# A recommendation tower on one core: x0 and x0R laid out by DMA instead of by TensorE transposes

### What is the reference?

```python
e = jnp.stack([tbl_0[ids[:, 0]], ..., tbl_38[ids[:, 38]]], axis=1)      # 1024 x 39 x 16
x0 = xk = e
for W in (f0, f1, f2):                   # 39*39 x 128, 128*39 x 128, 128*39 x 128
    z = jnp.einsum('bfd,bgd->bfgd', x0, xk).reshape(b, f * g, d)
    xk = jnp.einsum('bpd,pm->bmd', z, W)
    outs.append(xk)
z = jnp.sum(jnp.concatenate(outs, axis=1), axis=-1)
h = jnp.concatenate([z, dense_ctx], axis=1)
h = jnp.maximum(h @ W_top1 + b_top1, 0.0)
h = jnp.maximum(h @ W_top2 + b_top2, 0.0)
y = h @ W_top3
```

### Which lines change?

Gathered rows go from `emb` to `x0_twice` straight, each 16-wide row as one run of 64 bytes; a group is stored in two DMAs of 1,248 runs, one for each copy, and the columns of a group are now ordered by sample, then column of the embedding. ScalarE copies `emb` to `emb_df` with its two inner dimensions swapped and stores it to `x0_rows`; `x0R` is loaded from there by SyncE in two halves. All transposes of x0 and x0R and their evacuations are gone, and the tile `emb` is free when the eight stores and the copy are done. SyncE issues the eight stores and then the ids at its third group's place. The low part of the second filter is formed in 13 pieces, and layer 1 of the first group waits for the first filter's split alone. The diff is cut to its core; the removed helpers are in the listing above.

```diff
@@ -93,20 +93,23 @@
-    LAG, TR_LAG = 1, 1
+    LAG, COPY_LAG = 1, 1
     CONTRACT_AT = ((2, 8, 14, 20), (56, 62, 68, 74), (82, 88, 94, 100), (122, 128, 134, 140))
-    X0R_SECOND_AT, X0T_AT, X0R_FIRST_AT = 11, (86, 92, 98, 104), 150
+    X0R_COPY_AT = 84
+    HALVES = 2
     L3_FIELDS = 4
     L3_AT = tuple(26 + 2 * i for i in range(-(-F // L3_FIELDS)))
     TOP1_AT, TOP2_AT, TOP3_AT = (50, 51, 53, 54), (61, 63), 70
     DIAG_AT = ((22, 25, 28, 31), (75, 76, 77, 79), (101, 102, 104, 105), (142, 144, 147, 149))
-    STORE_AT = (106, 107, 109, 111)
     GATHERS_FROM = 10
     PER_UNIT = 3
+    FIELDS_A_SPLIT = 3
+    SPLITS = 1 + F // FIELDS_A_SPLIT
     x0_twice = nc.dram_tensor("x0_twice", [CHUNKS, GRP, 2 * F, N], fp32).ap()
+    x0_rows = nc.dram_tensor("x0_rows", [CHUNKS, P, D, F], fp32).ap()
     f0_fg = nc.dram_tensor("f0_fg", [F, 2 * F, M], fp32).ap()
     f0_gf = nc.dram_tensor("f0_gf", [F, 2 * F, M], fp32).ap()
...
@@ -339,19 +334,62 @@
                 load_pair_a(c, g)
                 load_pair_b(c, g, len(PARTS) - 1)
+            def store_x0(c, g):
+                base = (c * GRP + g) * (2 * F * N)
+                for copy in range(2):
+                    sp.dma_start(AP(tensor=x0_twice.tensor, offset=value(base + copy * (F * N)),
+                                    ap=[[D, P // GRP], [N, F], [1, D]]),
+                                 emb[P // GRP * g:P // GRP * (g + 1), :, :]).then_inc(x0_stored[g][copy], 16)
+            def load_x0R(c, h):
+                first = isinstance(c, int) and c == 0
+                done = 2 * (2 * (c - 1) + h + 1)
+                sums, scales, diags = (0, 0, 0) if first else (
+                    worked_out(sp, each * done) for each in (SUMS * UG, ACTS * UG, J))
+                base = value(c * (P * D * F) + h * (U // HALVES * J * D * F))
+                stored = worked_out(sp, 16 * (c + 1))
+                sp.wait_ge(rows_stored, stored)
+                if not first:
+                    sp.wait_ge(summed, sums)
+                    sp.wait_ge(scaled, scales)
+                    sp.wait_ge(diag_ready, diags)
+                units = slice(U // HALVES * h, U // HALVES * (h + 1))
+                sp.dma_start(x0R[:, units, 0:F],
+                             AP(tensor=x0_rows.tensor, offset=base,
+                                ap=[[F, P], [J * D * F, U // HALVES], [1, F]])).then_inc(x0R_in[h], 16)
+            sp.wait_ge(gathered, 16 * F)
+            store_x0(0, 0)
             load_ids(1)
             load_pair_a(0, 0)
             for part in range(len(PARTS)):
                 load_pair_b(0, 0, part)
+            load_x0R(0, 0)
+            for g in range(1, GRP):
+                store_x0(0, g)
+            load_x0R(0, 1)
             load_pairs(0, 1)
             def body(c):
                 for g in range(GRP):
-                    if g == GRP - 1 and has_second_next(c):
-                        load_ids(c + 2)
+                    if g == GRP - 2 and not (isinstance(c, int) and c == LASTC):
+                        sp.wait_ge(gathered, value(16 * F * (c + 2)))
+                        for of in range(GRP):
+                            store_x0(c + 1, of)
+                        if has_second_next(c):
+                            load_ids(c + 2)
+                    if g == 0 and not (isinstance(c, int) and c == 0):
+                        load_x0R(c, 1)
                     two_on = after(*after(c, g))
                     if not (isinstance(two_on[0], int) and two_on[0] >= CHUNKS):
                         load_pairs(*two_on)
+                    if g == GRP - 2 and not (isinstance(c, int) and c == LASTC):
+                        load_x0R(c + 1, 0)
             chunks(sp, body, None)
...
@@ -369,7 +407,10 @@
                 pool.wait_ge(ids_in, value(16 * (c + 1)))
                 if not (isinstance(c, int) and c == 0):
-                    pool.wait_ge(tr_ready, value(tr_x0T(c - 1, GRP - 1) + 1))
+                    for g in range(GRP):
+                        for copy in range(2):
+                            pool.wait_ge(x0_stored[g][copy], value(16 * c))
+                    pool.wait_ge(emb_copied, value(c))
             def gather(fields):
                 for f in fields:
...
@@ -427,7 +468,7 @@
             dve.memset(x0R[:, :, F:FB], 1.0).then_inc(ones_set, 1)
             dve.wait_ge(ident_ready, 2)
-            dve.reduce_sum(own_sample[:], ident[:].rearrange("p (d j) -> p j d", j=J), AX.X).then_inc(setup_done, 1)
+            dve.reduce_sum(own_sample[:], ident[:].rearrange("p (j d) -> p j d", d=D), AX.X).then_inc(setup_done, 1)
             dve.reduce_sum(own_shift[:], ident[0:R1, 0:R1].rearrange("p (f k) -> p k f", k=KK),
                            AX.X).then_inc(setup_done, 1)
             dve.wait_ge(setup_done, 2)
...
@@ -444,10 +485,14 @@
                               ALU.mult).then_inc(setup_done, 1)
             dve.wait_ge(setup_done, 6)
-            for n, (low, whole, high) in enumerate(((w1_low, f0_sb, w1_high), (w2_low, f1_sb, w2_high))):
-                dve.wait_ge(weights_high, n + 1)
-                dve.tensor_tensor(low[:], whole, high[:].bitcast(fp32), ALU.subtract).then_inc(weights_split, 1)
+            dve.wait_ge(weights_high, 1)
+            dve.tensor_tensor(w1_low[:], f0_sb, w1_high[:].bitcast(fp32), ALU.subtract).then_inc(weights_split, 1)
+            dve.wait_ge(weights_high, 2)
+            for f in range(0, F, FIELDS_A_SPLIT):
+                fields = slice(f, f + FIELDS_A_SPLIT)
+                dve.tensor_tensor(w2_low[:, fields, :], f1_sb[:, fields, :], w2_high[:, fields, :].bitcast(fp32),
+                                  ALU.subtract).then_inc(weights_split, 1)
             def form(c, g, t):
...
@@ -479,7 +524,7 @@
                                   ALU.subtract).then_inc(x1_low_ready, 1)
                 dve.reduce_sum(r1_part[:, UG * g:UG * (g + 1), :],
-                               p_x1[:].rearrange("p (u d j) -> p u j d", d=D, j=J), AX.X).then_inc(parts_ready, 1)
+                               p_x1[:].rearrange("p (u j d) -> p u j d", d=D, j=J), AX.X).then_inc(parts_ready, 1)
             def r1_out(c):
...
@@ -502,7 +547,7 @@
                     wait(dve, joined, JOINS * (n - 1))
                     if g % 2 == 0 and u == 0:
-                        dve.wait_ge(tr_evac, value(tr_x0R(c, g // 2) + 1))
+                        dve.wait_ge(x0R_in[g // 2], value(16 * (c + 1)))
                 for f in range(BF * b, min(BF * (b + 1), F)):
                     i = f % BF
                     at = BF * BY_DVE.index(b) + i
...
@@ -541,36 +586,19 @@
         @block.scalar
...
+            def rows_copy(c):
+                act.wait_ge(gathered, value(16 * F * (c + 1)))
+                if not (isinstance(c, int) and c == 0):
+                    act.wait_ge(rows_stored, value(16 * c))
+                act.activation(emb_df[:].rearrange("p d f -> p f d"), emb[:], ACT.Copy).then_inc(emb_copied, 1)
+            def rows_store(c):
+                act.wait_ge(emb_copied, value(c + 1))
+                act.dma_start(AP(tensor=x0_rows.tensor, offset=value(c * (P * D * F)), ap=[[D * F, P], [1, D * F]]),
+                              emb_df[:].rearrange("p d f -> p (d f)")).then_inc(rows_stored, 16)
...
@@ -663,14 +691,11 @@
                     if t == TOP3_AT:
                         y_out(c - 1)
-            def evacuate_transposes(c, t):
-                if t == X0R_SECOND_AT:
-                    x0R_batch(c, 1)
+            def rows_out(c, t):
                 if not (isinstance(c, int) and c == LASTC):
-                    if t in X0T_AT:
-                        x0T_batch(c + 1, X0T_AT.index(t))
-                    if t == X0R_FIRST_AT:
-                        x0R_batch(c + 1, 0)
+                    if t == X0R_COPY_AT:
+                        rows_copy(c + 1)
+                        rows_store(c + 1)
             for k in range(2):
...
@@ -682,18 +707,15 @@
             act.wait_ge(filter2_in, 16)
             act.activation(w2_high[:], f1_sb, ACT.Copy).then_inc(weights_high, 1)
-            for k in range(GRP):
-                x0T_batch(0, k)
-            for g in range(GRP):
-                x0_store(0, g)
+            rows_copy(0)
+            rows_store(0)
             act.wait_ge(ones_set, 1)
-            x0R_batch(0, 0)
             for t in range(T1):
                 high(0, 0, t)
             x1_out(0, 0)
-            act.wait_ge(weights_split, 2)
+            act.wait_ge(weights_split, SPLITS)
             def body(c):
                 for g in range(GRP):
...
@@ -707,11 +729,9 @@
                             if k == X1_HIGH:
                                 x1_out(*after(c, g))
                         evacuate(c, t - LAG)
-                        evacuate_transposes(c, t - TR_LAG)
+                        rows_out(c, t - COPY_LAG)
                         if t in DIAG_AT[g]:
                             diag(c, g, DIAG_AT[g].index(t))
```

(31 more changed lines are left out.)

### What did one profiled run look like?

How to read it: one execution, slowest core, us unless ns; L and a number is a source line. 1 busy time by engine, 2 the same in 40 slices (tenths; PEclk the granted TensorE clock), 3 DMA queues, 4 the chain that set the end, 5 groups by cost and what they waited for, 6 DMA issues and landing times.

```text
span 1445.9 us, 26196 instructions
## 1 busy us (share of the span) xinstructions
PE 1308.5 (90%) x6072; PEld 1042.5 (72%) x6072; DVE 1193.4 (83%) x3473; ACT 871.3 (60%) x2805; POOL 1056.6 (73%) x958
## 2 busy tenths in 40 slices
PE   0179999999889998999899998999989999999998
PEld 0157677787668876787677876688766878788786
DVE  1179889989898898988898788998989889998991
ACT  2046666657565585656666566665756667765772
POOL 7658858886588866887488775888668886654562
PEclk9999999999999999999999999999999999999998
DMA  9331121111221112111211112211031112110000
GB/s 254 92 93 59 44 79 50 56 31 29 80 59 56 50 31 71 59 37 50 79 51 55 33 29 80 59 50 49 12 98 37 56 50 68 58 54 27 28 1 0
DMA packets 39903, 81.55 MB, mean 56 GB/s; under 512 B 10502, under 2 KB 19056, under 8 KB 39658
## 3 DMA queue, kind: packets, MB, share of 16 engines
q1 hardware_dynamic: 26824, 71.99, 15.7%
q0 software_dynamic: 9984, 2.58, 2.0%
q10 hardware_dynamic: 2928, 5.12, 1.5%
HBM read 74.54 MB, written 8.23 MB: 57 GB/s over the span
## 4 chain that ended last, share of the span: by engine, by line
PE 57%; DVE 10%; POOL 9%; issue 8%; DMA 7%; ACT 7%; SPq 2%; DVEq 0%; ACTq 0%; POOLq 0%
PE p_y L885 13%; PE p_y L888 12%; PE p_y L886 12%; DVE sum_y L512 7%; PE p_top L783 5%; POOL emb L376 5%; ACT scaled_y L604 4%; DMA ids_sb<-in_ids 3%; PE p_cross L769 3%; PE p_x L863 2%; PE p_x L864 2%; PE p_x L865 2%; ACT x_diag L613 2%; DMA x_twice<-x0T 2%; DVE prod L463 2%
## 5 line engine op out<-in xcount | busy, mean ns | idle before, releaser
L604 ACT ACTIVATE scaled_y<-p_y,x0R 128x128 f32<-128x128 f32 x2048 | 582.7, 375 | 279.9 <-PE p_y L888 201.8
L512 DVE SCALAR_TENSOR_TENSOR sum_y<-p_y,x0R,sum_y 128x128 f32<-128x128 f32 x2432 | 670.9, 339 | 51.8 <-PE p_y L888 50.4
L885 PE MATMUL p_y<-w_high,x_high 128*128 128x512 f32 (+1 forms) x1280 | 557.8, 436 | 53.5 <-ACT scaled_y L604 28.2
L888 PE MATMUL p_y<-w_high,x_low 128*128 128x512 f32 (+1 forms) x1280 | 503.9, 394 | 1.9 <-DMA emb<-in_tbl,ids_sb 1.9
L886 PE MATMUL p_y<-w_low,x_high 128*128 128x512 f32 (+1 forms) x1280 | 503.6, 393 | 0.0
L376 POOL DMA_INDIRECT emb<-in_tbl,ids_sb x312 | 326.5, 1046 | 98.1 <-issue 76.0
L885 PEld LDWEIGHTS p_y<-w_high,x_high 128*128 128x128 f32 x1280 | 244.4, 191 | 146.6 <-DVE sum_y L512 46.5
L888 PEld LDWEIGHTS p_y<-w_high,x_low 128*128 128x128 f32 x1280 | 244.1, 191 | 54.9 <-DMA emb<-in_tbl,ids_sb 2.4
L886 PEld LDWEIGHTS p_y<-w_low,x_high 128*128 128x128 f32 x1280 | 245.5, 192 | 47.0 <-issue 0.2
L582 ACT ACTIVATE prod_high<-prod 117x512 fp32r<-117x512 f32 x224 | 143.5, 641 | 208.4 <-DVE prod L463 202.1
L463 DVE TENSOR_TENSOR prod<-pair_b,pair_a 117x512 f32<-117x512 f32 x224 | 197.0, 879 | 60.9 <-DMA pair_b<-x_twice 34.7
(11 more groups left out here) (58 smaller groups left out, 819.9 us busy)
## 6 DMA issues: line engine op xcount, KB each, us to landing
pair_b<-x_twice SPq DMA_DIRECT2D x64, 702.0 KB
pair_a<-x_twice SPq DMA_DIRECT2D x32, 234.0 KB
pair_b<-x_twice SPq DMA_DIRECT2D x32, 234.0 KB
emb<-in_tbl,ids_sb POOLq DMA_INDIRECT x312
x_twice<-x0T ACTq DMA_DIRECT2D x32, 156.0 KB
f_fg<-in_L_rec_f SPq DMA_DIRECT2D x2, 760.5 KB
f_gf<-in_L_rec_f SPq DMA_DIRECT2D x2, 760.5 KB
wt<-in_W_top SPq DMA_DIRECT2D x1, 768.0 KB, 17.0
```

The source lines that it names most:

```text
L512: dve.scalar_tensor_tensor(sum_y[:, u % 2, i, :], p_y[k % YBANKS][:, i * P:(i + 1) * P], x0R[:, UG * g + u, f:f + 1], scaled_y[:, u % 2, 0 ...
L604: last = act.activation(scaled_y[:, u % 2, a, i, :], p_y[k % YBANKS][:, i * P:(i + 1) * P], ACT.Copy, scale=x0R[:, UG * g + u, BF * b + i: ...
L885: pe.matmul(bank, x1_high[:, g % 2, columns], high, start=True, stop=False)
L888: pe.matmul(bank, x1_low[:, g % 2, columns], high, start=False, stop=True).then_inc(y_ready, 1)
```

### How fast was the old version?

| what | value |
|---|---|
| median time | 1446.16 us |
| profiled execution | 1448.02 us, its span 1445.9 us |
| TensorE matmul busy | 1308.5 us (90%) |
| VectorE busy | 1193.4 us (83%) |
| GpSimd busy | 1056.6 us (73%) |
| ScalarE busy | 871.3 us (60%) |
| DMA, mean over the span | 56 GB/s |
| chain that ended last | PE 57%, DVE 10%, POOL 9%, issue 8%, DMA 7%, ACT 7% |

### Did it help?

Change in run time: -4.4%.

The changed kernel takes 1382.79 us (median of four runs, 1379.37 to 1384.25) where the kernel before takes 1446.10 us: a ratio of 0.9555 with a 95% interval of 0.9532 to 0.9579, some 63 us less by the medians and 64 by the ratio. The span of the profiled execution is 1382.4 us.

The account below looks back on a forecast made before the run. Away from the start TensorE, busy 90% of the span, was taken to bound the kernel; 1,446 - 26 - 30 = 1,390 us, taken as 1,394 because VectorE will not follow fully, range 1,368 to 1,440.

Parts of the forecast that it names:

- TensorE's transposes: At each chunk change, transposes of x0 and x0R leave TensorE: 3.8 us a chunk, about 26 us over seven later chunks.
- the wait of GpSimd for the ids: In a join, GpSimd's wait of up to 10.6 us should vanish with ids asked earlier: 5 us for six chunks, 30 us.
- the start: Second filter's split in pieces, last gather perhaps 4 us sooner, but two stores precede the first pair load: zero net.
- ScalarE's evacuations and store issues: ScalarE loses six evacuations and four store issues a chunk, gains one copy and one store; not the limit, counted as nothing.
- a VectorE that doesn't follow: VectorE, 83% busy, will not follow the gains fully: 1,394 us taken instead of 1,390.
- The danger: Eight stores of 1,248 64-byte runs, with ids behind, may land too late, stalling GpSimd in the same join; slower 0.15.
- The bad case: At 6 us a store, eight take 48 us, some 16 us late; six chunks, less the old 10, end near 1,465 us.

### Why was the prediction right, and where it wasn't?

The forecast of 1,394 us and its direction were right (1382.79 us measured). It named two gains, TensorE's transposes (26 us) and the wait of GpSimd for the ids (30 us), and took the start for zero. The ids were right, the transposes were put some four to six times too high (26 us for the 4 to 7 measured), and a third gain of about the same size as the ids was missing. That the number came within 11 us is partly luck: some 20 us too much for the transposes stood against 20 to 25 us for the gain that it didn't count.

**The main cause of the gain is that the next chunk's data are asked for in time**, the ids (25.7 us alone) and the loads of the pairs (20 to 25 us), not that work was taken from an engine. The runs cut the way from before to after into four steps. Each is the difference of two ratios to the kernel before, times 1,446 us; each ratio is good to 0.16 to 0.34%, 2 to 5 us, so that a step is good to some 4 to 6 us and the two small ones are hardly clear of the noise:

| kernel | ratio | step |
|---|---|---|
| before | 1 | |
| before, ids asked for one group earlier | 0.9822 | 25.7 us |
| changed, next chunk's pair loads held back, old transposes, evacuations and stores done idly | 0.9779 | 6.2 us |
| the same, pair loads not held back | 0.9604 | 25.3 us |
| changed | 0.9555 | 7.1 us |

*The ids* were to be asked for one group earlier, ahead of the pair loads; this was forecast at 30 us and gave 25.7 us alone. GpSimd waited 10.3 us a chunk for them inside a join, TensorE some 5 us a chunk for the bank that the join held up. That step of the forecast held. In the changed kernel the same queue place costs only 14 us (1397.23 us with the ids put back behind the pair loads), because those loads no longer wait for late stores and GpSimd waits 3.4 us a chunk.

*The transposes* were the step that failed: "they stand in TensorE's own order", so 3.8 us a chunk were to return. With them put back on TensorE, read by nothing, the kernel took 1387.18 us, 4 us more by the medians. TensorE is busiest, but it isn't the limit at every moment: over four chunks the transposes add 7.3 us to its busy time and take 3.8 us from its idle time, and its waits for a bank that VectorE still holds fall from 11.0 us to 0.7. The forecast had set 4 us aside for a VectorE that doesn't follow; that is where most of the transposes' gain went. ScalarE's evacuations and store issues, counted as nothing, were nothing: with all of them added as well it took 1386.19 us, 3.4 us more than the changed kernel by the medians, 7.1 us by the ratios.

*The missing term* is what the old path decided by its place, not by its length. x0 went to DRAM only after the last transpose and its evacuation, and had landed 3.6 us after unit 10's first join began. The pair loads of the next chunk followed, VectorE waited up to 3.2 us for `pair_a` at each change of chunk, and TensorE for VectorE. From the gathered tile the stores go 27 us before that join, and `pair_a` is loaded as soon as its tile is free, 5.7 us earlier against the join than before. These 5.7 us are what counts: with the pair loads held back to step 112 of the chunk's 160, where `pair_a` is as late as before, the changed kernel took 1402.77 us, 20 us more, with VectorE waiting for `pair_a` again; held to step 108 it took 1384.18 us, and VectorE didn't wait.

*The start* was forecast as zero for the wrong reason. Its parts gained: the last gather begins 4.9 us sooner, layer 2 begins at 78.5 us for 90.45 us. It was given back on GpSimd: the gathers of the second chunk need the tile that the stores still read, wait 23.15 us and end at 100.3 us, so the first join ends at 105.7 us for 105.5. With a tile of its own for the first chunk it ended at 96.1 us, the first chunk's output came 8.0 us sooner, and the kernel took 1375.10 us, which by the overlap of the two intervals is not clear of noise.

*The danger* named, slow stores in 64-byte runs, did not come: eight stores of 1,248 runs are issued within 7.5 us, 0.9 us each, not 6, and land a median 3.7 us after their issue. The bad case that was put at 1,465 us for such slow stores doesn't come out of its own terms either: six chunks with stores 16 us late, less the old wait of 10 us, and 26 us off for the transposes, make 1,456 us.

The clock had a part in what a wait costs. In the kernel before TensorE stood idle 4.7 to 5.2 us at each of the four waits for the ids in the loop, and in the 10 us stretches in which these waits end (380, 550, 720 and 890 us) its granted clock is 0.66, 0.83, 0.83 and 0.66, with matmuls after the wait starting 0.43 us apart where they start 0.23 us apart at full rate:

```profile
552.49 0.80 PE L885 MATMUL p_y<-w_high,x_high 128*128 128x512 f32 x1 [4.85 <-ACT scaled_y L604]
553.09 0.63 PE L886 MATMUL p_y<-w_low,x_high 128*128 128x512 f32 x1
...
554.79 0.63 PE L888 MATMUL p_y<-w_high,x_low 128*128 128x512 f32 x1
555.22 0.47 PE L885 MATMUL p_y<-w_high,x_high 128*128 128x512 f32 x1
555.52 0.39 PE L886 MATMUL p_y<-w_low,x_high 128*128 128x512 f32 x1
555.76 0.39 PE L888 MATMUL p_y<-w_high,x_low 128*128 128x512 f32 x1
```

After 4.85 us of idleness it runs at the lower of its two levels, 1.2 GHz, for another 2.7 us, and then at 2.4 GHz. In the changed kernel its idle gaps for a bank are at most 1.7 us and the granted clock is 1.00 in every 10 us from 320 to 960 us. The Trainium skill, "TensorE: Matmul & The Clock Gate", section "What's actually happening", says that an engine left idle is throttled to 1.2 GHz and that activity releases it; the trace agrees, with the 0.43 and 0.23 us above. With the ids alone asked for earlier TensorE is busy 3.2 us less over four chunks (641.9 us for 645.1) for the same 3,033 matmuls. That the clock is the whole of this is likely and not shown.

### What carries over to other kernels?

When a step of preparation is taken off an engine, ask first when its product becomes available and what is queued behind it; here the engines' time was worth 3 to 7 us, and the earlier moment of the ids and of the pair loads 20 to 25 us each. Ask then what else the transfer waits for: the stores went out some 28 us earlier, but the load behind them could move by 5.7 us only, until its tile was free. A load that a slack consumer needs should not stand in a queue behind loads that wait for something. To test for lateness, hold the transfer back in small steps: held to step 108 of the chunk's 160 the pair loads cost nothing and held to step 112 they cost 20 us, and the first of these runs alone, set a little too early, would have told the wrong story.

### What did the runs show of the hardware?

Stores in 64-byte runs went at some 86 GB/s: eight stores, 9,984 runs or 0.64 MB, were issued in 7.45 us, and the slices of 0.45 us that they fill read 85 and 86. Of the changed kernel from 327 to 345 us: SyncE's issue, then GB/s in 40 slices, then packets, then KB each and median us to landing.

```profile
327.49 7.45 SPq L341 DMA_DIRECT2D x_twice<-emb  x8
```

```profile
GB/s 0 0 0 69 85 86 86 86 85 86 76 47 121 99 84 52 270 365 150 101 102 89 51 3 0 127 278 114 14 0 0 0 0 0 0 0 137 82 314 355
DMA packets 10596, 1.63 MB, mean 90 GB/s; under 512 B 10285, under 2 KB 10285, under 8 KB 10595
...
x_twice<-emb SPq DMA_DIRECT2D x8, 78.0 KB, 3.7
```

The Trainium skill, "DMA: Bandwidth & Descriptors", section "Specifications", gives 512 B as the least transfer for full rate; the trace agrees: a pair load in the last slice reaches 355 GB/s, so the short runs are slow beside it, and still fast enough here. The two go in opposite directions, so the run's length isn't the only difference between them.

The length of TensorE's program in the loop seems to show up as a wait. With the transposes in it, real or idle, the instruction queue q8 carries 60 or 61 packets and TensorE waits about 2 us, at most 2.1 to 2.5, at each of the loop's four turns for nothing that the profile names ("issue": 8.1 to 8.9 us in four); without them it carries 24, and that wait isn't there. That the two belong together is read from their standing together in all runs, and wasn't tried apart.

One long VectorE operation seems to hold a gather. Beside the split of the second filter in one piece, 5.36 us, one gather took 5.65 us and ended 0.8 us after it; beside 13 pieces of together 6.18 us, each of the four gathers there took 1.1 to 1.2 us, and others take 0.94. The Trainium skill, "SBUF — State Buffer", section "SBUF: two separate sides", says that VectorE and GpSimd share a pair of ports as a lock held for a whole instruction, and that a VectorE operation with two inputs in SBUF, as the split is, takes it only against a GpSimd operation that reads SBUF. The durations agree with such a lock if the gather counts as one that reads; no run here shows that.
